# Order of the first two feed-forward chunks, GpSimd's low parts, and the key stage's banks

### What does this kernel compute?

```python
x = x + tanh(g_xattn[0]) * channel_attention(ctx, ctx, layernorm(x))     # softmax over 128, / sqrt(128)
x = x + tanh(g_ffn[0]) * gated_lora_experts(layernorm(x))                # 64 experts of rank 8, top 16
# cross attention: rmsnorm of the layernorm, 32 heads of 128, bias and mask, residual inside
y = rmsnorm(n := layernorm(x)) ; q, k, v = y @ Wq.T, ctx @ Wk.T, ctx @ Wv.T
s = softmax(where(mask, q @ k.T + position_bias, -inf)) ; s = where(mask, s, 0)
x = x + tanh(g_xattn[1]) * (n + (s @ v) @ Wo.T)
# feed-forward, hidden 1376, weights as packed 4-bit values with one scale for each 64
n = layernorm(x)
x = x + tanh(g_ffn[1]) * ((silu(n @ dequant(w1, s1).T) * (n @ dequant(w3, s3).T)) @ dequant(w2, s2).T)
```

### Which lines change?

Chunk one's high and low weight parts get a place of their own (`f0_hi`, `f0_lo`), its scales too, and it is dequantised and split earlier in the last head pair. Chunk two is dequantised in that pair and split around the start of the layer norm. TensorE makes chunk one's two products of token half 0, then chunk two's of token half 0 (one ahead and one behind the transposes of half 1), then chunk one's of half 1 and its output, then chunk two's of half 1 and its output. In the last rows of the attention the order of transposes, output tiles and attend is another, and the statistics of two token groups are taken earlier. In the key stage the banks of the seven products are shifted by three, the waits at its start name other counts, and VectorE takes two low parts earlier. The diff, without blank lines and with part of its context left out:

```diff
@@ -205,7 +205,7 @@
...
 
-            return 0 if i is PAIRS and k == 5 else 5 + place(i, k, first) % 3
+            return {2: 1, 3: 0, 4: 7, 5: 5}[k] if i is PAIRS else 5 + place(i, k, first) % 3
 
@@ -234,7 +234,8 @@
...
         f_hi, f_lo = R[:, 12288:12288 + CHUNK], R[:, 12288 + CHUNK:12288 + 2 * CHUNK]
-        h_hi, h_lo = R[:, 0:1024], R[:, 1024:2048]
+        f0_hi, f0_lo = R[:, 0:CHUNK], R[:, 2048:2048 + CHUNK]
+        h_hi, h_lo = R[:, 8192:9216], R[:, 9216:10240]
 
@@ -253,7 +254,9 @@
...
         fd = RAW2[:, 1024:1024 + CHUNK]
-        fd0 = XN[:, 4:7, :].rearrange("p b d -> p (b d)")
+        fd0 = R_F[:, 2048:2048 + CHUNK]
+        fd1 = XN[:, 4:7, :].rearrange("p b d -> p (b d)")
+        fs0 = RAW1[:, 2048:2048 + 2 * DC * P], F[:, 2048:2560]
         nw = RAW2[:, 3584:4096]
...
@@ -310,13 +313,15 @@
...
+
+        LN4 = LAST0 + 1
 
...
                 return (7, 2, 3, 4, 5, 6)[g % 6]
-            return (6, 7, 5, 4, 6, 7, 6, 7)[g - grp(LN3_T, 0)] if g <= LAST0 else (g + 4) % 8
+            return (6, 7, 5, 4, 6, 7, 6, 7)[g - grp(LN3_T, 0)] if g <= LAST0 else (2, 3, 6, 4, 5, 7, 6, 4)[g - LN4]
 
@@ -335,7 +340,7 @@
...
         def kp_bank(j, n):
-            return (7 * j + n) % 6
+            return (7 * j + n + 3) % 6
 
...
@@ -472,17 +475,21 @@
...
+
+            sp.wait_ge(w_ready[Q_MAIN], PAIRS)
+            sp.dma_start(fw, words[0]).then_inc(ld_words, 16)
+            sp.wait_ge(w_ready[V_ALL], PAIRS)
+            sp.dma_start(fs0[0], scales[0, :, 0:2 * DC * P]).then_inc(ld_scales_0, 16)
+            sp.dma_start(fs0[1], scales[0, :, 2 * DC * P:CHUNK]).then_inc(ld_scales_0, 16)
             sp.wait_ge(sc_done, PAIRS * 4 - 3)
...
-
-            sp.wait_ge(w_ready[Q_MAIN], PAIRS)
-            sp.dma_start(fw, words[0]).then_inc(ld_words, 16)
-            for k in (V_ALL, O_ALL):
-                sp.wait_ge(w_ready[k], PAIRS)
-            sp.dma_start(fs, scales[0]).then_inc(ld_scales, 16)
-            with sp.Fori(1, HC) as j:
+            sp.wait_ge(deq_s, 7)
+            sp.dma_start(fw, words[1]).then_inc(ld_words, 16)
+            sp.wait_ge(w_ready[O_ALL], PAIRS)
+            sp.dma_start(fs, scales[1]).then_inc(ld_scales, 16)
+            with sp.Fori(2, HC) as j:
                 sp.wait_ge(w_ready[O_ALL], PAIRS)
@@ -656,6 +663,15 @@
...
 
+            def lows(n, fd=fd, f_hi=f_hi, f_lo=f_lo):
+                pool.wait_ge(f13_hi, n + 1)
+                for part in (slice(0, DC * P), slice(DC * P, 2 * DC * P)):
+                    made = pool.tensor_tensor(f_lo[:, part], fd[:, part], f_hi[:, part].bitcast(F32), ALU.subtract)
+                made.then_inc(f13_ready, 1)
+                pool.wait_ge(f2_hi, n + 1)
+                pool.tensor_tensor(f_lo[:, 2 * DC * P:CHUNK], fd[:, 2 * DC * P:CHUNK],
+                                   f_hi[:, 2 * DC * P:CHUNK].bitcast(F32), ALU.subtract).then_inc(f2_ready, 1)
+
@@ -669,6 +685,8 @@
...
                         weight_sums(i + 1)
+                    if u == 2 and not more:
+                        lows(0, fd0, f0_hi, f0_lo)
                 o_lo(i)
@@ -679,17 +697,11 @@
...
 
-            def lows(n, fd=fd):
-                pool.wait_ge(f13_hi, n + 1)
-                pool.tensor_tensor(f_lo[:, 0:2 * DC * P], fd[:, 0:2 * DC * P],
-                                   f_hi[:, 0:2 * DC * P].bitcast(F32), ALU.subtract).then_inc(f13_ready, 1)
-                pool.wait_ge(f2_hi, n + 1)
-                pool.tensor_tensor(f_lo[:, 2 * DC * P:CHUNK], fd[:, 2 * DC * P:CHUNK],
-                                   f_hi[:, 2 * DC * P:CHUNK].bitcast(F32), ALU.subtract).then_inc(f2_ready, 1)
-
-            lows(0, fd0)
-            inverse_root(4)
-            with pool.Fori(1, HC) as j:
+            half_root(4, 0)
+            pool.wait_ge(nmr_ready, 7)
+            lows(1, fd1)
+            half_root(4, 1)
+            with pool.Fori(2, HC) as j:
                 lows(j)
@@ -838,8 +850,8 @@
...
             early_out(EARLY_TILES - 1)
+            later_first(0)
             normalise(3, 1)
-            later_first(0)
             for j in range(1, LATER):
@@ -861,11 +873,11 @@
...
 
-            def split_13(n, fd=fd):
+            def split_13(n, fd=fd, f_hi=f_hi):
                 act.wait_ge(deq_s, n * 7 + 6)
...
 
-            def split_2(n, fd=fd):
+            def split_2(n, fd=fd, f_hi=f_hi):
                 act.wait_ge(deq_s, n * 7 + 7)
@@ -883,6 +895,9 @@
...
                     n = k if k < 2 else k - 4
+                    if first and k == 0:
+                        for part in range(4):
+                            act.wait_ge(kp_spilled[part], 16 * LATER)
                     copy(v[:, 2 * n:2 * n + 2, :], PS[fill_bank(i, k, first)].rearrange("p (a b) -> p a b", a=2)
@@ -905,7 +920,7 @@
...
                     if u == 3 and last:
-                        split_13(0, fd0)
+                        split_13(1, fd1)
                     elif u == 3:
@@ -915,44 +930,55 @@
...
                     exped.then_inc(exp_s, 1)
-                    if u == 3 and last:
-                        split_2(0, fd0)
+                    if u == 1 and last:
+                        split_13(0, fd0, f0_hi)
+                        split_2(0, fd0, f0_hi)
                     if u in V_FILLS and not (first and u == 0):
...
 
-            for u in range(4):
-                act.wait_ge(kp_spilled[u], 16 * LATER)
             pair(0, first=True)
...
             attended(PAIRS, 0)
+            split_2(1, fd1)
 
...
                 hi_T(LN4 + b, b, xT_hi)
-            act.wait_ge(f2_ready, 1)
+            act.preload_act_table(ACT.Silu)
+
+            def activated(j, t, done):
+                act.wait_ge(ab_done, done)
+                act.activation(hbuf[t], PS[hid_bank(t, 0)], ACT.Silu).then_inc(silu_s, 1)
+
+            def hidden_high(j, t):
+                for q in H_PARTS[t]:
+                    act.wait_ge(h_s, j * 3 + (q + 1))
+                    copy(h_hi[:, h_cols(q)], h_part(q)).then_inc(h_hi_s, 1)
+
+            act.wait_ge(f2_ready, 2)
             normalise(4, 1)
+            activated(0, 0, 1)
+            hidden_high(0, 0)
             for b in half(1):
                 hi_T(LN4 + b, b, xT_hi)
-            act.preload_act_table(ACT.Silu)
+            activated(0, 1, 5)
+            hidden_high(0, 1)
 
...
                 for t in range(2):
-                    act.wait_ge(ab_done, j * 4 + (2 * t + 1))
-                    act.activation(hbuf[t], PS[hid_bank(t, 0)], ACT.Silu).then_inc(silu_s, 1)
-                    for q in H_PARTS[t]:
-                        act.wait_ge(h_s, j * 3 + (q + 1))
-                        copy(h_hi[:, h_cols(q)], h_part(q)).then_inc(h_hi_s, 1)
+                    activated(j, t, j * 4 + (2 * t + 1))
+                    hidden_high(j, t)
                 if more:
...
 
-            with act.Fori(0, HC - 1) as j:
+            with act.Fori(1, HC - 1) as j:
                 chunk(j, True)
@@ -1193,9 +1219,15 @@
...
             def scaled(n, part, fd=fd):
-                dve.wait_ge(ld_scales, n * 16 + 16)
+                dve.wait_ge(ld_scales, n * 16)
                 dve.wait_ge(deq_s, n * 7 + 5)
...
+
+            def scaled_0():
+                dve.wait_ge(ld_scales_0, 32)
+                dve.wait_ge(deq_s, 5)
+                for part, scale in zip(W_PARTS, fs0):
+                    dve.tensor_tensor(fd0[:, part], fw[:, part], scale, ALU.mult).then_inc(deq_s, 1)
 
@@ -1253,12 +1285,12 @@
...
                 later_add(j, 1, out_free(0), kp_ps(j, KP_22), kp_u, 0)
+                if j == 1:
+                    for b in (4, 5):
+                        lo_T(grp(LN3_T, b), b, xT_hi, xT_lo)
                 later_add(j, 2, kp_u, kp_ps(j, KP_6), kp_u, 1)
...
                 later_add(j, 4, kp_out[1], kp_ps(j, KP_3), kp_out[1], 3)
-                if j == 1:
-                    for b in (4, 5):
-                        lo_T(grp(LN3_T, b), b, xT_hi, xT_lo)
                 later_add(j, 5, kp_u, kp_ps(j, KP_7), kp_u, 4)
@@ -1359,21 +1391,27 @@
...
                         query_sums(u)
-                    if u == 2 and last:
-                        nibbles(0)
                     if u == 3 and last:
-                        scaled(0, W_PARTS[0], fd0)
+                        scaled(1, W_PARTS[0], fd1)
                     outs = [] if first and u == 1 else list(O_FILLS.get(u, []))
...
                         add_out(i, k, first)
+                    if u == 3 and last:
+                        added_stats(8)
                     maxima(u)
...
                         add_out(i, k, first)
+                    if u == 0 and last:
+                        nibbles(0)
+                    normed(u)
+                    if u == 0 and last:
+                        scaled_0()
+                    if u == 1 and last:
+                        nibbles(1)
                     if u == 3 and last:
-                        scaled(0, W_PARTS[1], fd0)
-                    normed(u)
+                        added_stats(9)
```

(156 more changed lines are left out.)

### What did one profiled run look like?

One profiled execution on the slowest core, in us unless ns is written; L12 is line 12 of the kernel. 1 busy time (PEld: TensorE's weight loads), 2 busy tenths in 40 slices (PEclk: granted clock), 3 DMA queues, 4 the chain that ended last, 5 costly groups with the idle time before them and its releaser, 6 DMA issues.

```text
span 1113.2 us, 18771 instructions
## 1 busy us (share of the span) xinstructions
PE 1093.4 (98%) x6268; PEld 949.7 (85%) x6268; DVE 733.3 (66%) x1693; ACT 430.6 (39%) x1030; POOL 458.8 (41%) x329
## 2 busy tenths in 40 slices
PE   9999999999999999999999999999999988999998
PEld 7788878777989989999999899898898876888886
DVE  5745778996565665665566566666656686677775
ACT  4462332233443443443443444444343353222221
POOL 4554447884533534434434443443443321122121
PEclk9999999999999999999999999999999998999999
DMA  8433034543321321230231221221221121312312
GB/s 294 161 114 95 1 116 158 161 147 119 91 58 52 89 74 35 89 88 26 84 89 39 74 85 52 66 89 43 66 89 42 57 86 57 113 59 111 113 57 75
DMA packets 39242, 97.83 MB, mean 88 GB/s; under 512 B 5280, under 2 KB 7328, under 8 KB 39088
## 3 DMA queue, kind: packets, MB, share of 16 engines
q1 hardware_dynamic: 39008, 97.46, 27.2%
q10 hardware_dynamic: 208, 0.04, 0.0%
HBM read 78.61 MB, written 18.87 MB: 88 GB/s over the span
## 4 chain that ended last, share of the span: by engine, by line
PE 91%; DVE 5%; issue 2%; ACT 1%; POOL 0%; DMA 0%; DVEq 0%; POOLq 0%; ACTq 0%
PE psum L1442 25%; PE psum L1444 25%; PE psum L1443 25%; PE psum L1738 5%; PE psum L1670 5%; PE psum L1636 2%; DVE F L1242 2%; PE psum L1459 1%; PE psum L1466 1%; PE psum L1563 1%; DVE X L1146 1%; DVE X L1430 0%; DMA keys<-F 0%; PE psum L1515 0%; PE psum L1516 0%
## 5 line engine op out<-in xcount | busy, mean ns | idle before, releaser
L570 POOL TENSOR_TENSOR R<-RAW,R 128x1024 fp32r<-128x1024 f32 x48 | 115.0, 2410 | 185.6 <-ACT R L699 185.6
L1442 PE MATMUL psum<-R 128*128 128x512 f32 x464 | 187.8, 405 | 2.9 <-DVE X L1216 1.5
L1444 PE MATMUL psum<-R 128*128 128x512 f32 x464 | 181.5, 391 | 0.0
L1443 PE MATMUL psum<-R 128*128 128x512 f32 x464 | 181.3, 391 | 0.0
L699 ACT ACTIVATE R<-RAW 128x1024 fp32r<-128x1024 f32 (+3 forms) x123 | 100.5, 848 | 134.0 <-DVE RAW L1410 66.7
L1442 PE MATMUL psum<-R,cT 128*128 128x256 f32 x512 | 149.8, 293 | 0.0
L1444 PE MATMUL psum<-R,cT 128*128 128x256 f32 x512 | 144.6, 282 | 0.0
L1443 PE MATMUL psum<-R,cT 128*128 128x256 f32 x512 | 144.6, 282 | 0.0
L1315 DVE CUSTOM_DVE_ANT_0 RAW<-psum,RAW 128x128 f32<-128x128 f32 x256 | 59.2, 287 | 126.8 <-PE psum L1738 126.8
L664 POOL TENSOR_TENSOR RAW<-RAW 128x512 f32<-128x512 f32 x64 | 82.7, 1293 | 118.3 <-DVEq L1320 118.3
L915 ACT ACTIVATE RAW<-RAW,u_nmx 128x128 f32<-128x128 f32 x256 | 99.6, 392 | 26.9 <-DVE u_nmx L1319 26.9
(11 more groups left out here) (193 smaller groups left out, 2308.9 us busy)
## 6 DMA issues: line engine op xcount, KB each, us to landing
RAW<-in_weights SPq DMA_DIRECT2D x54, 512.0 KB, 4.3
kst<-keys SPq DMA_DIRECT2D x64, 256.0 KB, 2.7
keys<-F SPq DMA_DIRECT2D x44, 256.0 KB, 2.0
RAW<-in_words SPq DMA_DIRECT2D x11, 773.0 KB, 4.4
RAW<-in_scales SPq DMA_DIRECT2D x11, 768.0 KB, 5.7
keys<-kst SPq DMA_DIRECT2D x20, 256.0 KB, 2.2
kraw<-in_weights SPq DMA_DIRECT2D x10, 256.0 KB, 3.9
kraw<-in_weights SPq DMA_DIRECT2D x5, 512.0 KB, 4.8
```

The costliest lines, as they stand in the source:

```text
L570: pool.tensor_tensor(lo, raw, hi.bitcast(F32), ALU.subtract).then_inc(w_ready[part], 1)
L1442: pe.matmul(o, wh, mh, start=first, stop=False)
L1443: pe.matmul(o, wh, ml, start=False, stop=False)
L1444: return pe.matmul(o, wl, mh, start=False, stop=last)
```

### What were the times without the change?

| | before |
|---|---|
| time, median of 3 | 1115.79 us (1114.38 to 1115.94) |
| the profiled execution's own time | 1115.47 us |
| its span in the profile | 1113.2 us |
| TensorE matmul busy | 1093.4 us (98%) |
| TensorE weight load busy | 949.7 us (85%) |
| VectorE busy | 733.3 us (66%) |
| ScalarE busy | 430.6 us (39%) |
| GpSimd busy | 458.8 us (41%) |
| share of TensorE in the chain that ended last | 91% |

### What did the forecast say?

The prediction took TensorE, busy 98% of the span, as the bound. Terms 2.4 + 1.1 + 1.2 + 2 - 0.5 = 6.2 us, plus perhaps 1 us in the key stage, gave 1108.5 us, range 1104.0 to 1113.0 us.

### What happened to the run time?

New time over old: 1.0045, so close to no change.

The changed kernel takes 1120.05 us (median of 6, 1118.38 to 1120.83), the kernel before 1115.03 us beside it: ratio 1.0045, 95% interval 1.0032 to 1.0058. It is 5 us slower. The profiled execution has a span of 1118.0 us (1113.2 before); TensorE is busy 1094.5 us (1093.4), VectorE 738.7 (733.3), ScalarE 430.6 (430.6), GpSimd 460.7 (458.8).

The account below looks back on a forecast made before the run.

Parts of the forecast that it names:

- 6.2 us around the start of the feed-forward: Last softmax to layer norm and feed-forward start: gains 2.4 + 1.1 + 1.2 + 2, less 0.5 us given back.
- 1 us in the key stage: Key stage: three TensorE waits for VectorE's additions make 2.0 us; new banks may give 1 us of it.
- gave back 0.5 us: Cost of second chunk's low parts beside the layer norm and more VectorE and ScalarE work in the last pair: 0.5 us.
- The rival that I named: Last pair: late output weights' low part and delayed normalise give 6 us gap, half clock, 1119 us; slower over 0.2%: 0.05.
- 1.1 us for VectorE's negation: Last softmax: GpSimd's chunk one low parts leave it, where VectorE's 128x4 negation took 1.29 us; up to 1.1 us gained.
- 1.2 us for the transposes: Transposes of P no longer stand behind an output tile that waited 1.25 us for VectorE's addition; 1.2 us gained.
- 2.4 + 2 for the wait and the clock: Feed-forward start: 24 next-chunk matmuls hide the 2.43 us wait for second half's low parts; clock mostly stays up, 2 us.

### Why was the prediction wrong?

**The main cause.** I forecast 1108.5 us, about 7 us faster (6.2 us around the start of the feed-forward and 1 us in the key stage); it came out 5 us slower, 1120.05 against 1115.03 us. The cause is a meeting of two engines in the last head pair. VectorE's five shifts that unpack the second chunk's words (`tensor_scalar` on integers in SBUF) now run exactly while GpSimd makes the first chunk's low parts, the last bias addition and the output weights' low part. Four of the five end 0.14 to 0.16 us behind the end of a GpSimd instruction, and the five take 7.4 us instead of 2.0. The query sums stand behind them, TensorE waits 5.46 us for those, and its granted clock is 0.50 afterwards until about 904.5 us, by estimate another 2.85 us. Together 8.3 us. Moving only GpSimd's low parts of the first chunk behind the output weights' low part brought the kernel to 1111.2 us, ratio to before 0.9973 (0.9964 to 0.9983); moving only the shifts by one unit brought it to 1112.04 us, ratio 0.9978. From 1.0045 to 0.9973 are 0.72%, 8.0 us, close to the 8.3 us that the trace gives.

**Which step failed.** The sum gave back 0.5 us for more VectorE and ScalarE work in the last pair and for the second chunk's low parts beside the layer norm. The work in the last pair alone cost 8 us. I had counted the work by its busy time and its engine, not by what the other engine does meanwhile. The price was in the profile: the negation of 128x4 values is a `tensor_scalar` too and took 1.29 us beside GpSimd and 0.17 us without, and the first chunk's shifts took 4.09 us in the kernel before, the third of them 2.45 us beside one GpSimd instruction of 2.48 us, against 2.04 us for the five in the feed-forward. I used the first of these as a gain and didn't ask where the change puts five more such instructions. The diff shows both halves: the shifts in the second unit and the low parts in the third, which GpSimd begins as soon as ScalarE has the high parts.

**The rival that I named** came within about 1 us: a fresh gap of 6 us in the last pair with half clock behind it, 1119 us. But I put it down to the output weights' low part being late, or to dequantisation delaying the normalise. The output weights' part ended at 895.7 us, as early as before (895.5), and TensorE wasn't waiting for it: with only the shifts moved, and GpSimd's order left as the change made it, the gap is gone. The chance of 0.05 was too small for a path whose pieces I had seen.

**The forecast gains came in part.** With the meeting taken out by moving the low parts, the kernel takes 1111.2 us, 3.0 to 3.6 us less than before (by ratio and by medians) where about 7 were forecast. The places are read from single profiled executions:
- Up to the layer norm. The first normalise begins at 914.19 us before and at 911.9 to 913.2 us in the four kernels without the meeting (low parts moved, shifts moved, and two more built on the first), 1.0 to 2.3 us earlier. The forecast for this stretch was 3.3 us: 1 us in the key stage, 1.1 us for VectorE's negation and 1.2 us for the transposes. From the first maximum of the head pairs to the first normalise the gain is 0.5 to 1.3 us of the 2.3 forecast.
- The key stage: the head pairs' first maximum starts at 262.0 to 262.7 us in the five kernels with its part of the change, at 263.2 us before. That is 0.5 to 1.2 us for 1 us forecast, but not as forecast, so the size was met by luck. I expected the new banks to shorten TensorE's waits for VectorE's additions, 2.0 us in three. They are 2.3 to 3.4 us in these kernels, with a new one of 1.8 us at about 188 us. Waits of 1.2 and 0.6 us where the head pairs begin are gone instead, and near the start of the stage one for a low part fell from 1.8 to 0.8 us, while one of 0.9 to 1.1 us came in. The stage's part was not undone by itself, so which of its edits does this is not shown.
- The new order of the chunks is worth 3.5 to 3.9 us: with it alone undone the kernel takes 1115.09 us and waits 3.67 us for the second half's low parts. I had forecast 2.4 + 2 for the wait and the clock. But against the kernel before, the stretch from the first normalise to the end gains only 1.8 us (197.2 us against 199.0), since without the order it would take 201.1 us.
- The clock still falls once: 0.83 from 915 to 925 us, behind waits of 1.3 and 1.9 us. Before, it was 1.00 there and 0.77 from 925 to 940 us.
- What I left out are two waits that the new order makes: ScalarE takes the first silu behind the second half's normalise (0.9 us), and VectorE unpacks the third chunk ahead of half 1 of the second chunk's hidden product and so comes late to its output additions (1.5 us). With both moved the kernel takes 1109.3 us, ratio 0.9945 (0.9930 to 0.9960), and the stretch behind the first normalise 194.6 us, 4.4 us less than before.

So the term for the last pair failed by far the most, the two new waits were missing from the sum, and the negation and the transposes gave less than their 2.3 us.

### What carries over to other kernels?

Cost an instruction that moves by what runs beside it in its new place, not by its own time: look up the same opcode in the trace once with GpSimd idle and once with GpSimd busy, and count the instructions, since each small one can pay a whole GpSimd instruction, as four of the five shifts did here. In this kernel, which TensorE fills to 98%, the stall of 5.46 us was paid twice, once as a wait and once as half clock behind it. Two changes that each are free (low parts earlier on one engine, unpacking earlier on the other) have to be looked at as a pair, on a time line of both engines.

### What did the runs show of the hardware?

VectorE is not slowed by GpSimd as a whole; it depends on the form of the instruction. From the changed kernel, beside running GpSimd instructions: `tensor_scalar` on SBUF waits (128x4: 0.17 us alone, 2.19 us beside a GpSimd instruction of 2.4 us), a `tensor_tensor` with both inputs in SBUF waits too (128x512: 0.69 us alone, 1.71 us beside the bias addition), and those with one input in PSUM don't (128x512: 0.69 us alone and 0.69 us beside it). From the changed kernel's timeline, each VectorE instruction behind the GpSimd instruction that it ran beside:

```profile
302.55 1.29 POOL L680 TENSOR_TENSOR RAW<-RAW 128x512 f32<-128x512 f32 x1
302.67 1.71 DVE L1361 TENSOR_TENSOR RAW<-RAW,u_rs 128x512 f32<-128x512 f32 x1
...
311.27 1.29 POOL L680 TENSOR_TENSOR RAW<-RAW 128x512 f32<-128x512 f32 x1 [7.43 <-DVEq L1352]
311.53 0.69 DVE L998 TENSOR_TENSOR R<-psum,R 128x512 fp32r<-128x512 f32 x1 [0.20 <-ACT R L711]
```

The Trainium skill, SBUF — State Buffer, section Who interferes with whom, says the same: VectorE and GpSimd share a pair of ports, whichever issues first has it for its whole instruction, `tensor_scalar` can take it in a two-port mode, and a `tensor_tensor` contends when both inputs lie in SBUF. By that rule a shift that comes while a GpSimd instruction runs waits for its end, and the trace agrees, with the 0.14 to 0.16 us between their ends. It agrees the other way round too: where the `tensor_tensor` of 128x512 with both inputs in SBUF started first, at 266.01 us, it took its 0.69 us, and GpSimd's addition of 128x256, started at 266.04 us, took 1.27 us instead of 0.74. That the shifts ran in such a mode isn't shown, though 0.81 us for the shift of 128x1024 with GpSimd idle, against 1.22 us for a `tensor_tensor` of that size, fits it.

The granted clock fell to 0.50 while TensorE stood still for 5.46 us, and came back about 5.7 us after work began again. It fell as well where TensorE had waits of 1.3 us up to 911.5 us and 1.9 us up to 918.2 us (0.83 over 915 to 925 us, in the kernel with the low parts moved), and not in the last pair where it waited 0.17 us. The length of one wait doesn't tell it all: at about 188 us, in a stretch with the same code, a wait of 1.82 us was followed by a clock of 0.50 from 190 to 192 us in the kernel with the low parts moved, and one of 1.77 us by 1.00 in the changed kernel.
